# A four-layer block of two attentions and two mixers: front projected once and stacked by transfers, null keys' halves in one product, output product in f16 halves

### What does this kernel compute?

```python
x = x + attn_a(layernorm(x))      # 16 heads of 8: causal, window of 128 keys, every 64th key global
x = x + ffn(layernorm(x))         # r * (relu(k)^2 @ W_v.T), token shift, sigmoid gate
x = x + attn_b(layernorm(x))      # 16 heads of 64, two null keys a head
x = x + ffn(layernorm(x))
...
# attn_a
q, k, v = split((x @ Wqkv).reshape(b, s, 3, 16, 8))
y = softmax(mask(q @ k.T / sqrt(8))) @ v
return y.reshape(b, s, d) @ Wproj
...
# attn_b
xn = layernorm(x) * norm_g + norm_b
q = l2norm(xn @ Wq) * q_scale
k = l2norm(concat(null_k, x @ Wk)) * k_scale
sim = 8 * q @ k.T - slope[h] * distance          # causal
out = softmax(sim) @ concat(null_v, x @ Wv)
return out.reshape(b, n, 1024) @ Wout
```

### What does the change do?

The front projects queries and keys once each, in the order of the weight's columns; ScalarE writes the high half of the result and VectorE the low half (`hl`), and SyncE copies the halves with 12 transfers each into the rows of `ka4` and `qa4`. The order of the rows becomes part, head, column. The null keys' high and low halves stand in one operand of eight columns; VectorE's reduction adds the two halves. The output product takes `obt` and `wout` as f16 halves; VectorE writes the low half of `obt`. The strings of `WEAVE` and the numbers of `LAG` are others.

```diff
...
 LAG = {
-    "SP": {"F": 10, "P": 108, "Z": 116, "S": 80, "V": 32},
+    "SP": {"F": 126, "P": 108, "Z": 232, "S": 80, "V": 32},
     "POOL": {"F": 125, "P": 108, "Z": 116, "S": 80, "V": 32},
-    "PE": {"F": 96, "P": 85, "Z": 120, "S": 81, "V": 32},
-    "ACT": {"F": 94, "P": 84, "Z": 120, "S": 80, "V": 32},
-    "DVE": {"F": 113, "P": 98, "Z": 127, "S": 80, "V": 32},
+    "PE": {"F": 31, "P": 54, "Z": 104, "S": 81, "V": 32},
+    "ACT": {"F": 2, "P": 54, "Z": 84, "S": 52, "V": 32},
+    "DVE": {"F": 28, "P": 54, "Z": 93, "S": 80, "V": 31},
 }
...
-        ht = half(front_space, 4 * S, 5 * S)
+        hl = half(front_space, 4 * S, 6 * S)
...
-        obt = scratch[:, 3072:4096].rearrange("p (n s) -> p n s", s=S)
+        obt = half(scratch, 3072, 4096)
...
-        wout = sb("wout", [P, 8, D])
+        wout = sb("wout", [P, 2, 8, D], F16)
...
+        nkx = sb("nkx", [P, 2, NN * H], F16)
+        nkh, nkl = nkx[:, 0, :], nkx[:, 1, :]
...
+        STACKS = 16 * GR * REPS
...
+                    def stack(dst, parts, stacked):
+
+                        for r, part in enumerate(parts):
+                            for g in range(GR):
+                                sp.dma_start(dst[r * 32:(r + 1) * 32, g, :], hl[g * 32:(g + 1) * 32, part, :]).then_inc(stacked, 16)
+
                     def front(n):
+                        if n == 8:
+                            sp.wait_ge(a_lo, at(a_lo, 1))
+                            stack(ka4, (0, 0, 1), a_stacked)
+                        if n == 9:
+                            sp.wait_ge(a_lo, at(a_lo, 2))
+                            stack(qa4, (2, 3, 2), a_qstack)
...
-                            pool.wait_ge(a_stacked, at(a_stacked, g + 1))
+                            pool.wait_ge(a_stacked, at(a_stacked, STACKS))
...
+                            pe.wait_ge(a_qstack, at(a_qstack, STACKS))
...
-                        if 6 <= n < 14:
+                        if 6 <= n < 8:
                             a = n - 6
-                            kind, grp = 1 - a // 4, a % 4
                             pe.wait_ge(xl_ready, at(xl_ready, 1))
-                            if a > 1:
-                                pe.wait_ge(a_stacked, at(a_stacked, a - 1))
-                            product(PROJ_A[a % 2][:], wa4h[:, kind, grp, :], wa4l[:, kind, grp, :], xh_a[:], xl_a[:]
-                                    ).then_inc(a_proj, 1)
+                            product(PROJ_A[a][:], wa2h[:, 1 - a, :], wa2l[:, 1 - a, :], xh_a[:], xl_a[:]).then_inc(a_proj, 1)
...
-                                ins = product(oo, kqh[:, Q, b, s], kql[:, Q, b, s], kk, kl_, first=(i == 0 and b == 4 * hf))
+                                pe.matmul(oo[:, :, :, at_], kqh[:, Q, b, s], kk[:, :, :, of],
+                                          start=(i == 0 and b == 4 * hf), stop=False, skip_group_check=True)
+                                pe.matmul(o[:, :, at_], kql[:, Q, b, s], kk[:, 0, :, of], start=False, stop=False, skip_group_check=True)
...
-                                    ins = pe.matmul(Z0[:, 512 + i * P:512 + (i + 1) * P], obt[:, arg % 2, i * P:(i + 1) * P],
-                                                    wout[:, arg, :], start=(arg == 0 and i == 0), stop=(arg == PAIRS - 1),
-                                                    skip_group_check=True)
+                                    hi, lo = [obt[:, 2 * x + arg % 2, i * P:(i + 1) * P] for x in range(2)]
+                                    ins = product(Z0[:, 512 + i * P:512 + (i + 1) * P], hi, lo, wout[:, 0, arg, :], wout[:, 1, arg, :],
+                                                  first=(arg == 0 and i == 0), last=(arg == PAIRS - 1))
...
-                            copy(ht[:, a % 2, :], PROJ_A[a % 2][:]).then_inc(a_hi, 1)
+                            copy(hl[:, 2 * a, :], PROJ_A[a][:]).then_inc(a_hi, 1)
...
-                            copy(obt[:, arg % 2, :], Z0[:, 0:S]).then_inc(b_obt, 1)
+                            copy(obt[:, arg % 2, :], Z0[:, 0:S]).then_inc(b_obh, 1)
...
-                            v.scalar_tensor_tensor(out=dst[:, grp, :], in0=ht[:, a % 2, :], scalar=lo_rows[:, 2 * kind:2 * kind + 1],
-                                                   in1=PROJ_A[a % 2][:], op0=ALU.mult, op1=ALU.add).then_inc(a_stacked, 1)
+                            v.tensor_tensor(hl[:, 2 * a + 1, :], PROJ_A[a][:], hl[:, 2 * a, :], ALU.subtract).then_inc(a_lo, 1)
...
+                        if kind == "turn":
+                            v.wait_ge(b_obh, at(b_obh, arg + 1))
+                            v.tensor_tensor(obt[:, 2 + arg % 2, :], Z0[:, 0:S], obt[:, arg % 2, :], ALU.subtract).then_inc(b_obt, 1)
...
```

More of the change, by code:

```diff
@@ L59 @@
         "FFFFFFFFFFFFFFFFFFFFFFFFFFFFFFFFFFFFFFFFFFFFFFFFFFFFFFFFFFFFFFFFFFFFFFFFFFFFFFFFFFFFFFFFFFFFFFFF"
-        "FFPPPPPPPPPPPPPPPPPPPPPPPPPPPPPPPPPPPPPPPPPPPPPPPPPPPPPPSSSSSSSSSSSSSSSSSSSSSSSSSSSSSSSSSSSSSSSS"
-        "VVVVVVVVVVVVVVVV"),
+        "FFSSSSSSSSSSSSSSSSSSSSSSSSSSSSSSSSSSSSSSSSVVVVVVVVVVVVVVVVPPPPPPPPPPPPPPPPPPPPPPPPPPPPPPPPPPPPPP"
+        "PPPPPPPPPPPPPPPP"),
     "POOL": (
-        "FFFFFFFFFFFFFFFFFFFFFFFFFFFFFFFFFFPPPPPPPPPPPPPPPPPPPPPPPPPPPPPPPFFFFFFFPPPFFFFFFPPPPPPPPPPPPPPP"
@@ L64 @@
-        "PFFFFFFPPPPSSSSSSSSSSSSSSSSSSSSSSSSSSSSSSSSSSSSSSFFFFFFFFFFFFFFFFFFFFFFFFFFFFFFFFFFFFFFFFFFFFFFF"
-        "FFFFFFFFFFFFFFFFFFFFFFFFFFFFFFFFFFSSFFZZZZZZZZZZZZZZZZZZZZZZZZZZZZZZZZZZZZZZZZZZZZZZZZZZZZZZZZZZ"
+        "FFFFFFFFFFFFFFFFFFFFFFFFFFFFFFFFFFFFFFFFFFFFFFFPPPPPPPPPPPPPPPPPPPPPPPPPPPPPPPPFFFFFFPPPPPPPPPPP"
+        "PPPPPPPPPPPSSSSSSSSSSSSSSSSSSSSSSSSSSSSSSSSSSSSSSSSFFFFFFFFFFFFFFFFFFFFFFFFFFFFFFFFFFFFFFFFFFFFF"
+        "FFFFFFFFFFFFFFFFFFFFFFFFFFFFFFFFFFFFFFZZZZZZZZZZZZZZZZZZZZZZZZZZZZZZZZZZZZZZZZZZZZZZZZZZZZZZZZZZ"
@@ L66 @@
         "VVVVVVVVVVVVVVVV"),
     "PE": (
[L68 to L71, removed]
+        "FSSFZZFFFFZZSSFZFFFZFSSZFFFZSSFZFSSZVSSZFSSZVSSZFSSZFSSZFVSSZZVSSVFFFFSSVZZFFFSSVZFFFVSSVSSZZSSV"
@@ L72 @@
+        "FFFFFSSVFFFFZZSSVZZSSVZZPPPPFFFFFFFFVZZVPPPVPFFZPPZFPPPZFZPPFPFFFPPFFFFFPZZZZZFFPFFPPZZZFFPFPFFF"
+        "FFPFPFPFFZZZFPFFFFPPFFPFFFFFPPFFFPFPFFPFZZFFFPPFFFFZPPFZFPFPFZFPFFPFFZFFZFFPPPFFFPFFFFPFZFPFFFZP"
+        "FFFFZFZFPPZFPFZF"),
     "ACT": (
-        "PFPFFFZZPPFFPPFFFFPFFFFFFFFFPPPPPFFFFFFPFFFFFPPPPFPPFFFPPFFPPFFFFFFPPPFFFPPFFFZZZZZZZZZZZZZZZZPZ"
-        "PFFFSFFFSSFFFSSFFFSSFSFSSSFFSSFSSSFFFSSFFSFFZZZZZZZZZZZZZZSFFZSFFSFFSFFFSZSFSZSFFFSSFFFSSFFZZSFF"
-        "SSSZZFFFFSSFFFSPZZFFFSSZZFFPPPFFFFFFZZPPPPPZZPFFFFFFFFPPPFFPPFFZZZZZPPPPFFFFZZZPPPFFFFZZPFFFFFFP"
+        "SSSFFFFSSFFFZZSPSFFSZZSFSZZSSZZPPPFFFFFFFFZZPPPPPPZZPPPPPFFFFFFFFZZZZZFFPPPPFFZZZPFFFFPPZZPFFFFP"
@@ L76 @@
+        "FFFFFFPFPFFFZZPFFPFFFFPFFFPPFFFPFFFPPPPFFFFFFPPFFFFFPPFPPFFFPFFFPPFFFFFFFFPPFFFFFFFFFPPFFFFFFPPP"
+        "FFPFFZZZZZZZZZZZZZZZZPFZSFFFSFFSFFFFSSFFSSSFFSSSSFFFSSSSSSFSSZZZZZZZZZZZZZZSZFFFSSFFFSSZFFSSZFFS"
         "VVVVVVVVVVVVVVVV"),
     "DVE": (
-        "ZPPFFPFFPFFPPPFFZZFFPPFFZZZPPFFPFFFFPFPZZPFFPPPFFFPFFFPFPFFZZZFFFPFFFZPPZFFFPPFFFZFFFFFFPPFZPPPZ"
-        "FFPZPPPZFFFPZFFFPPFZFFPPZPPFFFZZFFFZPPZZFFFZZZFFFFFFZFFFFZZVZZZFFFFFFZZZVZVZZVVFFFFFFFFFFFFFFFVF"
-        "FFFFVFFFVFFVFFFVFVFFPFFFVPFFVFPFFVPFFPVFFVFFFPPFPFPFPFFZZZZZZZZZZZZZZZZZSSSSSSSSSSSSSSSSSSSSSSSS"
+        "ZVZFFFFFFFFFFFFFFFZZZFFVFVFFVZZFFFVZFFVZVFFFFVFFPVFFFZZVPZZFFFVZZPVZZPVPVZZFFFFFFFFPPPVFPPZZFPPP"
@@ L81 @@
+        "FZZZPFPFFZFFPPFFZZFFPPFFZZZPFFPPFFPFFFFFFPFPZZFFPPFFFPFFFPFPFFPFFFPPFFFPZZZFFFPPFFFZFFFPFFFZPFPP"
+        "ZFFPPZPFFFPPFFFZFPFFPFFFZFFFPFFFZPFFFZPZFFFPZPFFFFPZZPZZZZZFFFFFFZZZZZVZSSSSSSSSSSSSSSSSSSSSSSSS"
         "SSSSSSSSSSSSSSSS"),
@@ L189, in program @@
         wst = scratch[:, 0:2048]
+        wst_out = scratch[:, 1024:2048].rearrange("p (c n) -> p c n", c=8)
         wst_kv = kqh[:].rearrange("p k b s -> p (k b s)")[:, 0:4 * H * DB].bitcast(F32)
-        wa4 = scratch[:, 2048:3072].rearrange("p (k g c) -> p k g c", k=2, g=GR)
+        wa2 = scratch[:, 2048:2048 + 2 * D].rearrange("p (k c) -> p k c", k=2)
         wa_sb = scratch[:, 3072:3072 + 3 * D]
@@ L218, in program @@
         part_rows = sb("part_rows", [P, GR * REPS])
-        rep_rows = sb("rep_rows", [P, REPS])
         lift_rows = sb("lift_rows", [P, GR])
@@ L242, in program @@
         epsb = sb("epsb", [P, 4])
-        wa4h = sb("wa4h", [P, 2, GR, P], F16)
-        wa4l = sb("wa4l", [P, 2, GR, P], F16)
+        wa2h = sb("wa2h", [P, 2, D], F16)
+        wa2l = sb("wa2l", [P, 2, D], F16)
         wavh = sb("wavh", [P, D], F16)
@@ L259, in program @@
         odd = sb("odd", [P, NN * H])
-        nkh = sb("nkh", [P, NN * H], F16)
-        nkl = sb("nkl", [P, NN * H], F16)
+        nkx = sb("nkx", [P, 2, NN * H], F16)
+        nkh, nkl = nkx[:, 0, :], nkx[:, 1, :]
         nv_sb = sb("nv_sb", [NROWS, 2, DB])
@@ L330, in program @@
         a_hi = sem("a_hi")
+        a_lo = sem("a_lo")
+        a_qstack = sem("a_qstack")
         a_stacked = sem("a_stacked")
@@ L383, in program @@
         b_normed = sem("b_normed")
```

(59 more changed lines are left out.)

### What did one profiled run look like?

One profiled execution on the slowest core, in us unless ns is written; L12 is line 12 of the kernel. 1 busy time (PEld: TensorE's weight loads), 2 busy tenths in 40 slices (PEclk: granted clock), 3 DMA queues, 4 the chain that ended last, 5 costly groups with the idle time before them and its releaser, 6 DMA issues.

```text
span 2686.0 us, 84556 instructions
## 1 busy us (share of the span) xinstructions
PE 2507.0 (93%) x34932; PEld 1626.1 (61%) x34932; DVE 1964.2 (73%) x4280; ACT 1754.1 (65%) x2775; POOL 1471.4 (55%) x2448
## 2 busy tenths in 40 slices
PE   2769999999999999999999999999999999999977
PEld 0335757657575765757566575756657575665746
DVE  6358595977869587695958769596886959688572
ACT  1246757667675766768577676867767686776755
POOL 3024737556473755647375663746566374656455
PEclk9779999999999999999999999999999999999988
DMA  1000000000000000000000000000000000000000
GB/s 43 1 5 2 7 5 6 6 2 6 6 7 5 7 6 2 6 6 7 5 6 2 6 6 6 7 5 7 2 6 6 6 7 5 6 2 6 2 5 6
DMA packets 20567, 16.42 MB, mean 6 GB/s; under 512 B 1856, under 2 KB 19936, under 8 KB 20064
## 3 DMA queue, kind: packets, MB, share of 16 engines
q1 hardware_dynamic: 20192, 11.02, 1.4%
HBM read 6.82 MB, written 4.19 MB: 4 GB/s over the span
## 4 chain that ended last, share of the span: by engine, by line
PE 70%; DVE 14%; POOL 10%; ACT 3%; issue 2%; DVEq 0%
PE scores_b L1192 11%; POOL km L853 8%; PE out_a L1001 5%; PE scores_a L979 4%; PE peaks_a L943 4%; PE scores_a L982 3%; PE peaks_b L1258 3%; PE scores_b L542 3%; PE peaks_a L947 3%; PE peaks_b L1153 3%; PE scores_b L544 2%; PE scores_b L543 2%; DVE scratch L1619 2%; PE out_b L1224 2%; DVE tops L1638 2%
## 5 line engine op out<-in xcount | busy, mean ns | idle before, releaser
L899 POOL TENSOR_TENSOR pl<-scratch,ph 128x256 f16<-128x256 f32 x1280 | 818.6, 671 | 286.6 <-ACT ph L537 285.9
L853 POOL TENSOR_TENSOR km<-front_space,head_rows 96x256 f16<-96x256 f16 x512 | 302.5, 622 | 503.8 <-PE scores_a L982 378.4
L887 POOL TENSOR_TENSOR kql<-scratch,kqh 128x256 f16<-128x256 f32 x512 | 333.0, 684 | 394.2 <-ACT kqh L537 394.2
L1416 ACT ACTIVATE scratch<-scores_b 128x1024 f32<-128x1024 f32 x320 | 326.7, 1021 | 118.4 <-PE scores_b L1202 99.5
L1638 DVE TENSOR_REDUCE tops<-peaks_b 128x2 f32<-128x1024 f32 (+2 forms) x384 | 320.9, 864 | 77.5 <-PE peaks_b L1162 74.2
L1339 ACT ACTIVATE front_space<-scores_a 128x512 f32<-128x512 f32 x448 | 265.2, 592 | 162.9 <-PE scores_a L982 161.5
L1483 DVE TENSOR_REDUCE amin<-peaks_a 128x2 f32<-128x512 f32 (+1 forms) x448 | 307.0, 685 | 63.5 <-PE peaks_a L947 62.1
L537 ACT ACTIVATE ph<-scratch 128x1024 f16<-128x1024 f32 x320 | 338.0, 1056 | 17.2 <-PE out_b L1226 13.8
L1224 PE MATMUL out_b<-vbh,ph 128*128 128x65 f16 x2560 | 285.7, 194 | 0.0
L1226 PE MATMUL out_b<-vbh,pl 128*128 128x65 f16 x2560 | 285.1, 194 | 0.0
L1225 PE MATMUL out_b<-vbl,ph 128*128 128x64 f16 x2560 | 284.7, 193 | 0.0
(11 more groups left out here) (319 smaller groups left out, 6707.4 us busy)
## 6 DMA issues: line engine op xcount, KB each, us to landing
x_in<-in_L_attn_a_x SPq DMA_DIRECT2D x16, 256.0 KB, 2.9
out<-x_b SPq DMA_DIRECT2D x16, 256.0 KB, 2.3
kqh<-in_L_attn_b_Wkv SPq DMA_DIRECT2D x1, 1024.0 KB, 4.8
scratch<-in_L_attn_b_Wq SPq DMA_DIRECT2D x1, 512.0 KB
wout<-in_L_attn_b_Wout SPq DMA_DIRECT2D x1, 512.0 KB
scratch<-in_L_attn_a_Wqkv SPq DMA_DIRECT2D x1, 192.0 KB
nv_sb<-in_L_attn_b_null_kv SPq DMA_DIRECT2D x12, 4.0 KB
wproj<-in_L_attn_a_Wproj SPq DMA_DIRECT2D x1, 64.0 KB
```

The lines of the kernel that those rows point to most:

```text
L853: ins = nc.gpsimd.tensor_tensor(km[0:ROWS, kt % 3, g * GR + j:g * GR + j + 2, :], ka4[0:ROWS, g, kt * P:(kt + 1) * P].unsqueeze(1).broadca ...
L887: ins = nc.gpsimd.tensor_tensor(kql[:, a % 8 // 4, pair_of(a), s], raw[:, a % 8, s], kqh[:, a % 8 // 4, pair_of(a), s], ALU.subtract)
L899: ins = nc.gpsimd.tensor_tensor(pl[:, f % RING, s], pf[:, f % 3, s], ph[:, f % RING, s], ALU.subtract)
L1416: act.activation(pf[:, f % 3, :], Z1[:], ACT.Exp).then_inc(b_exp, 1)
```

### How long did it take before?

| what | value |
|---|---|
| time, median of 3 runs (range) | 2691.6 us (2685.29 to 2691.62) |
| profiled execution: time / span | 2687.76 us / 2686.0 us |
| mean granted TensorE clock | 0.971 |
| TensorE (PE) busy | 2507.0 us, 93%, 34932 matmuls |
| VectorE (DVE) busy | 1964.2 us, 73% |
| ScalarE (ACT) busy | 1754.1 us, 65% |
| GpSimd (POOL) busy | 1471.4 us, 55% |
| chain that ended last | PE 70%, DVE 14%, POOL 10%, ACT 3% |
| one VectorE pass of L1537, 128x512 | 0.74 us, 128 of them |
| input load of 256 KB, issue to landing | 2.9 us |

### What happened to the run time?

The edit cost 9.0% of the run time.

The changed kernel takes 2930.9 us (median; 2919.3 to 2945.8) against 2689.6 us before: a ratio of 1.0903, 95% interval 1.0850 to 1.0955. It is slower by 9%, where 2598 us was forecast.

The account below looks back on a forecast made before the run. The prediction took TensorE to bound the kernel (busy 146.1 of 150 us): 62, 28 and 13 us, together 103, off 2691.6 leave 2588, plus about 10 us of returning waits gives 2598 us, range 2560 to 2655.

Parts of the forecast that it names:

- 103 us leave TensorE: On TensorE: front products 62 us, output product 28 us and null keys 13 us leave, together 103 us of 2691.6.
- Some of the gain returns as waits, about 10 us: Across the interleaved engines: longer pair turns, 24 transfers a sequence and new interleaving return about 10 us, giving 2598.
- the sum: Whole kernel: 103 us of TensorE work taken from 2691.6 us leaves 2588 us, before any returning waits.
- The redrawn order: Interleaving of the engines' work: said only to be redrawn too, with no size of its own beside the 10 us.
- The other side's way: Stack transfers: twelve run serially at 2.9 us, 35 us; TensorE waits 10 us a sequence, 2748 us; slower had chance 0.07.

### Why was the prediction wrong?

**The main cause.** The work that left TensorE was as forecast, but two new waits took far more than it gave. First, the new order and timing start VectorE's last addition of a sequence inside an unbroken run of 20 GpSimd instructions. It takes 10.3 us in 14 of 16 sequences, where it took 0.7, and TensorE waits 125 us for it. Second, the 24 transfers that stack the projected halves occupy SyncE for 16 us a sequence, and TensorE waits 85 us for the last of them. A pause of GpSimd after the first four subtractions, which breaks the run, took the time from 2930.9 to 2773.9 us, with nothing else changed; letting the addition read one operand from PSUM in place of SBUF, alone, took it to 2840.2 us; six transfers in place of 24, of the same bytes but with the first group's rows for all four groups of heads, took it to 2827.4 us. With a pause after the first eight subtractions, the six transfers and the addition's product left in PSUM together the kernel took 2650.6 us, below the 2687.3 us of before. (With the six transfers three groups of heads get the wrong rows, so these two price the transfers and are no kernels to use.)

**"103 us leave TensorE": right.** The three terms were 62 us for the front's products, 28 us for the output product and 13 us for the null keys, all by the distance between starts. In the changed kernel TensorE's busy time fell only from 2507.0 to 2470.7 us, because the granted clock fell from a mean of 0.971 to 0.941: after a wait of 8.9 us TensorE ran 4.55 us at a granted clock of 0.52. The 2404 us of work that were to be left, at the old clock, are an estimated 2404 x 0.971 / 0.941 = 2481 us at the new one. In the run with the addition's product in PSUM, six transfers and the pause the clock was 0.973 and TensorE was busy 2408.6 us, 98 us less than before.

**"Some of the gain returns as waits, about 10 us": wrong, and this is the step that failed.** TensorE's idle time rose by 268 us, from 179 to 447. The prediction listed the longer turn of each pair, the 24 transfers and the redrawn interleaving, but worked the 10 us out from none of them. It counted GpSimd, VectorE and ScalarE as spare because they are busy less than TensorE (91.5, 114.5 and 103.4 of 150 us, against 146.1). Busy shares say nothing of when an instruction runs: VectorE's addition and GpSimd's subtractions had room enough in 150 us, but they met. The longer idle time also cost clock: another 67 us of busy time over the 2404 us that the sum left.

**The redrawn order: left without a price.** The prediction named it in one sentence. In the changed kernel the masks for three groups of heads stand ahead of the subtractions in GpSimd's queue, where only one did before, so the subtractions pile up and run without a gap. The forecast could not have read 10.3 us in the profile before, where the addition took 0.72 us (median). But a sign was there: the mixers' other addition from two SBUF operands took 1.20 us (median) where it could take 0.69, while GpSimd ran. The Trainium skill, "SBUF — State Buffer", section "Who interferes with whom", says that a VectorE instruction with two SBUF inputs contends with a GpSimd instruction that reads SBUF. The traces agree for the addition: from two SBUF operands it was held (10.3 us), and with one operand in PSUM it took 0.69 us beside the same run. But a scaling of a single tensor was held as well (5.2 us where it takes 0.17), which that sentence does not cover. The Trainium skill, "SBUF — State Buffer", section "SBUF: two separate sides", has whichever starts first keep the shared ports for its whole instruction; here the wait was not for one instruction, but lasted for 16, each 0.63 us after the other.

**The other side's way: right in kind, wrong in how it runs.** It had each stack of twelve transfers run one behind another at 2.9 us, 35 us in all, with TensorE waiting 10 us a sequence, for 2748 us. The transfers do overlap (1.9 us from issue to landing); what is serial is their issue, about 0.67 us each. The masks began 9.8 us after the first issue and TensorE was held about 6 us at a time (85 us in 14 waits). Six transfers instead of 24 were worth 103 us, some 6 us a sequence. The prediction gave such an outcome a chance of 0.07 and let the transfers into the sum only as a part of the 10 us.

**The old order, as tried, did not save it.** With the new work in the order of before the addition took 0.75 us, but the kernel took 2961.3 us: GpSimd stood in front of its masks waiting for the stack, and TensorE waited 142.9 us for subtractions queued behind them. The late masks held another VectorE subtraction, 1.12 us before, for 3.3 to 4.7 us; what that cost was not separated. Another part of that run's loss, 51 us of waiting for the new low halves, may come from where the experiment placed them, so the redrawn order is still not priced by itself.

**What stays open.** The best run, 2650.6 us, is still 63 us above the 2588 us that the sum alone gives, and its idle time is 241 us against 179: TensorE waits 38 us for VectorE's normalising steps ahead of two transposes (25.6 and 12.4), where it was 14.5 us before (14.0 and 0.5), and the rest was not taken apart. Nor is it settled why a run of GpSimd lets one addition in and not another. Before the change the addition began in a run of twelve instructions and took 0.73 us, after it in a run of 20 and took 10.3 us, and with the pause in a run of six, at the same point as in the run of 20, and took 1.03 us. The length alone does not decide: in the changed kernel the first mixer's addition from two SBUF operands took 0.80 us in runs of twelve, and the last addition once took 0.82 us in a run of 16. Not tried either was to let TensorE go on at the multiplication ahead of the held addition, the last that reads the banks TensorE waits for; VectorE itself would still stand.

### What carries over to other kernels?

When one engine bounds a kernel, what leaves it is worth its price only if no instruction that it waits for comes to lie inside a run of another engine that can hold it up, as GpSimd's run held VectorE here for 10.3 us; look for the instructions that read two tensors from SBUF, or are slower now and then in the profile, and ask what will run beside them after the change. Many small transfers cost their issue, one behind another on one queue: 24 took 16 us here, six with the same bytes 4 us. Judge a removal in two numbers, busy and idle: here the busy time came out within 5 us of the sum once most of the waits were gone (2408.6 against 2404 us), and the error lay in the idle time (268 us more) and in the lower clock that came with it (67 us).

### What did the runs show of the hardware?

- VectorE's 128x512 addition from two SBUF operands, 0.69 us alone, took 10.3 us when it began in a run of 20 GpSimd instructions and ended with the run; a scaling of 128x16, 0.17 us, took 5.2 us in the same way. Runs did not always hold it: in a run of twelve the addition took 0.73 us. The same addition with one operand in PSUM took 0.69 us beside the run.
- An SBUF-to-SBUF transfer of 32 KB held SyncE for about 0.67 us (24 in 16.07 us), and one of 128 KB for as long (6 in 4.01 us); from issue to landing they took 1.9 and 2.4 us.
- After 8.9 us without work TensorE's products of 512 columns began 0.43 us apart, twice the 0.21 us that they had soon after; the granted clock was 0.52 in the 4.55 us after the wait and 1.00 in the next 15 us. Over the run the mean granted clock was 0.941 with 447 us idle and 0.973 with 241 us, but 0.971 with the 179 us of the kernel before.
